# Order of the first chunk's weight traffic, quotients and last inverse in a recurrent layer on eight cores

**Profile.** One profiled execution on the slowest core, in us unless ns is written; L12 is line 12 of the kernel. 1 busy time (PEld: TensorE's weight loads), 2 busy tenths in 40 slices (PEclk: granted clock), 3 DMA queues, 4 the chain that ended last, 5 costly groups with the idle time before them and its releaser, 6 DMA issues.

```text
span 3016.3 us, 43283 instructions; the slowest of 8 cores (3003.1 to 3016.3 us)
## 1 busy us (share of the span) xinstructions
PE 2855.7 (95%) x14086; PEld 1274.1 (42%) x14086; DVE 1962.5 (65%) x2814; ACT 1454.2 (48%) x1903; POOL 50.4 (2%) x80
## 2 busy tenths in 40 slices
PE   3555999999999999999999999999999999999999
PEld 1222444444444444444444444444444444444444
DVE  6787577483857748485674848567483856748382
ACT  1566173552726356272634627264462726446271
POOL 1001110000000000000000000000000000000000
PEclk9777999999999999999999999999999999999999
DMA  9674783433525243352524335152433515344341
GB/s 249 181 224 149 159 210 95 146 114 102 157 74 161 84 144 116 101 161 68 161 86 144 116 99 168 61 163 92 132 124 98 171 53 164 96 124 117 97 120 46
DMA packets 191036, 386.51 MB, mean 128 GB/s; under 512 B 21089, under 2 KB 21218, under 8 KB 190818
## 3 DMA queue, kind: packets, MB, share of 16 engines
q1 hardware_dynamic: 176450, 346.25, 37.5%
q0 software_dynamic: 10064, 20.72, 4.1%
q10 hardware_dynamic: 4304, 16.78, 1.7%
HBM read 350.89 MB, written 48.23 MB: 132 GB/s over the span
## 4 chain that ended last, share of the span: by engine, by line
PE 88%; DMA 4%; DVE 3%; SPq 2%; issue 2%; ACT 1%; POOL 0%; DVEq 0%; ACTq 0%; POOLq 0%
PE PA L367 28%; PE PA L348 27%; PE PV L431 7%; PE PK L306 7%; PE PA L306 7%; PE PV L306 7%; DMA xg<-w_wpj 2%; SPq L1103 2%; DMA stg<-w_wfc 1%; PE PA L354 1%; PE PA L413 1%; PE PA L376 1%; PE PA L316 1%; PE PK L298 1%; DVE pm L653 1%
## 5 line engine op out<-in xcount | busy, mean ns | idle before, releaser
L348 PE MATMUL PA<-xn_ct,ring 128*128 128x512 bf16 x4096 | 924.0, 383 | 59.5 <-DVE ring L706 56.1
L367 PE MATMUL PA<-wpj,h 128*128 128x512 bf16 x4000 | 883.9, 379 | 0.5 <-ACT h L900 0.5
L348 PEld LDWEIGHTS PA<-xn_ct,ring 128*128 128x128 bf16 x4096 | 401.1, 98 | 562.4 <-issue 83.7
L367 PEld LDWEIGHTS PA<-wpj,h 128*128 128x128 bf16 x4000 | 390.0, 98 | 476.0 <-issue 8.8
L865 ACT ACTIVATE xg<-PA,scl 128x512 f32<-128x512 f32 x128 | 86.3, 686 | 761.5 <-PE PA L376 752.5
L635 DVE TENSOR_TENSOR xg<-xg,PV 128x512 f32<-128x512 f32 x128 | 87.9, 687 | 440.4 <-PE PV L431 353.3
L580 DVE TENSOR_TENSOR_SCAN ext<-vw,ext,PK 128x512 f32<-128x512 f32 x128 | 164.0, 1281 | 303.7 <-PE PK L306 285.0
L900 ACT ACTIVATE h<-PA,vec,scl 128x512 bf16<-128x512 f32 x512 | 356.6, 776 | 1.6
L900 ACT ACT_TABLE_LOAD x128 | 164.2, 1283 | 237.1 <-PE PA L354 236.1
L306 PE MATMUL PA<-xr,ring 128*128 128x512 bf16 x1024 | 225.2, 381 | 24.2 <-DVE xr L552 24.2
L306 PE MATMUL PK<-xk,ring 128*128 128x512 bf16 x1024 | 243.2, 380 | 0.0
(11 more groups left out here) (111 smaller groups left out, 2397.5 us busy)
## 6 DMA issues: line engine op xcount, KB each, us to landing
ring<-wfc_s SPq DMA_DIRECT2D x480, 256.0 KB, 2.9
xg<-xd SPq DMA_DIRECT2D x128, 256.0 KB, 2.8
y<-xg SPq DMA_DIRECT2D x128, 256.0 KB, 2.0
xld<-xd SPq DMA_DIRECT2D x62, 512.0 KB, 4.3
ring<-wr_s SPq DMA_DIRECT2D x112, 256.0 KB, 4.9
ring<-wk_s SPq DMA_DIRECT2D x112, 256.0 KB, 2.9
ring<-wv_s SPq DMA_DIRECT2D x112, 256.0 KB, 2.9
stg<-w_wfc SPq DMA_DIRECT2D x8, 2048.0 KB, 41.8
```

Source lines behind the costliest of these rows:

```text
L348: t = e.matmul(p, w[:, cb * 128:(cb + 1) * 128], xn_ct[:, o:o + 512], start=(cb == 0), stop=False)
L367: e.matmul(p, h[:, fb * 512 + tb * 128:fb * 512 + (tb + 1) * 128], wpj[:, o:o + 512], start=(fb == 0), stop=False)
```

**Starting point.**

| what | value |
|---|---|
| time, median of 3 | 3011.47 us (3011.41 to 3013.53) |
| profiled execution, its own time | 3018.07 us |
| its span (slowest core; all cores) | 3016.3 us (3003.1 to 3016.3) |
| busy share PE / DVE / ACT | 95% / 65% / 48% |
| last fc piece (`stg<-w_wfc`) lands, chain of waits | 53.15 + 38.30 us |
| first output product on the chain | 314.27 us |

**Reference program.**

```python
xn = layernorm(x)                        # x: 16 x 4096 x 1024
# recurrent half: mixes of xn with its predecessor in time
k, v, r = xk @ Wk.T, xv @ Wv.T, xr @ Wr.T
s = (sigmoid(r) * wkv(decay, first, k, v)) @ Wo.T    # wkv: scan along time
# feed-forward half: weights rounded to 8 bits, scale = max|W| / 127, plus LoRA
h = gelu(xn @ fq(W_fc).T + b_fc + 2 * (xn @ A_fc.T) @ B_fc.T)
f = h @ fq(W_proj).T + b_proj + 2 * (h @ A_proj.T) @ B_proj.T
x = x + s * silu(f)
```

**Change tried.** Seven places, nearly all in chunk 0. ScalarE asks for the passing pair ahead of the staying proj piece, takes a step's quotients ahead of its gelus, and the last inverse ahead of the four turned copies; TensorE's second `magnitude` therefore waits for those copies (they read the PSUM bank that it writes). VectorE reduces the passing pair last in a step. GpSimd's queue holds the casts of k and v from the second step on until all eight fc maxima are taken. SyncE's queue writes the receive weights' bf16 copies between the last four stores of chunk 0, two after each, and no longer at the start of chunk 1.

```diff
 magnitude(m), TensorE
                     if m == 1:
                         e.wait_ge(v_e1, 8)
                         e.wait_ge(v_bv, 8)
+                        e.wait_ge(a_T, 8)
 VectorE, step s of chunk 0
                     if s < 7:
                         for fb in range(4 * s + 4, 4 * s + 8):
                             round_fc(fb)
-                    if s < 6:
-                        largest_transit(s)
                     if s >= 2:
                         largest_proj(s - 1)
...
                         stats(1, 2)
                         stats(1, 3)
+                    if s < 6:
+                        largest_transit(s)
 ScalarE, step db of chunk 0
                         inverse(0, db - 1)
                         terms(0, db)
-                        stage_proj(db)
                         if db < 6:
                             pass_pair(db)
+                        stage_proj(db)
                     if db == 2 or db == 5:
                         deviation(1, db // 3)
-                    for fb in range(4 * db, 4 * db + 4):
-                        gelu(0, fb)
                     if db < 6:
                         for fb in range(4 * db + 8, 4 * db + 12):
                             quotient_fc(fb)
+                    for fb in range(4 * db, 4 * db + 4):
+                        gelu(0, fb)
+                inverse(0, 7)
                 for tb in range(4):
                     turned(1, tb)
-                inverse(0, 7)
 GpSimd
                 for db in range(8):
+                    if db == 1:
+
+                        e.wait_ge(v_pm, 8)
                     cast_slab(slab_k(0, db), w_wk, db)
                     cast_slab(slab_v(0, db), w_wv, db)
 SyncE
                         for s in range(RING):
                             e.wait_ge(q_st[s], kept(NSLAB + s))
-                        for db in range(8):
-                            keep_cast(slab_r(1, db), wr_s, db)
...
                         if 8 * i + g + 3 < 8 * NCH:
                             fetch_rest(8 * i + g + 3)
+                        if i == 0 and g >= 4:
+                            for db in (2 * g - 8, 2 * g - 7):
+                                keep_cast(slab_r(1, db), wr_s, db)
```

**Estimate beforehand.** Only chunk 0 can move, bounded by the path to the first output product, since TensorE runs without gaps from about 375 us. Gains of 4.0 + 12.0 + 7.7 + 3.0 = 26.7 us, taken as 24.5, give 2987 us; range 2980 to 2997.

**After the run.** Run time went down by 0.62%.

The changed kernel takes 2993.39 us (median of four, 2992.76 to 2994.05) against 3011.47 us: 18.1 us less, ratio 0.9938 with a 95% interval of 0.9918 to 0.9957. The prediction said 2987 us.

What follows compares the result with a forecast made beforehand.

Steps and rivals of the forecast that it cites:

- The ramp: Chunk 0's start, until the last fc weight piece lands: without the two casts it comes about 4.0 us sooner.
- The middle steps: Six chunk 0 steps paced by VectorE: its waits for the passing pair go, 12.0 us, nearly all on the path.
- the gelu order: Quotients ahead of gelus in the six middle steps: gains nothing, as ScalarE is idle 5 to 8 us in each.
- The end of the stage: Last inverse ahead of the four turned copies: maximum near 264.5 us, transpose from 272.36 to about 264.7, 7.7 us gained.
- The receive weights' copies: Copies to HBM asked for sooner: spare at most TensorE's 3.0 us wait for chunk 1's first fc slab.
- The sum: All four gains, 4.0 + 12.0 + 7.7 + 3.0 = 26.7 us, taken as 24.5 us.
- new waits in the six steps: Some of the 26.7 us is lost as the six steps want the same transfers in less time; 24.5 taken.
- The feared loss: Early copies to HBM hold SyncE's queue with chunk 0's stores and residual fetches: some 30 us slip, about 3017 us; slower 0.03.

Runs made afterwards that it cites:

- both halves: Changed kernel with the passing pair again asked for behind the staying proj piece and again reduced ahead of the proj reduction; 3000.06 us, ratio 0.9962.

**Why the prediction was right in direction and 6 us too low.**

**What made the kernel faster.** The 18.1 us (3011.47 to 2993.39) come nearly all from chunk 0, and the largest part from VectorE no longer waiting for the passing proj pairs. With the pair again asked for second and reduced ahead of the proj reduction, and all else as changed, the kernel took 3000.06 us: 6.7 us are given back, VectorE waits again 7.2 us for the pairs (mean of the cores), and the steps of chunk 0, from the last fc reduction to the last step's first scan, take 149.8 us instead of 142.0. It is the later reduction that suffices: with only the order of asking undone, the time stayed at 2993.85 us and the wait at 0.9 us. The casts that now wait let the last fc piece land 2.8 us sooner (2995.61 us without that wait), and the earlier inverse brings the proj maximum 3.1 us forward (2994.95 us with the inverse last); these two times lie within 2.3 us of the changed kernel's, so the two figures rest on the traces.

**The ramp: forecast 4.0 us, 2.8 shown.** The forecast divided the 1.05 MB that two held casts read by the 265 GB/s of the full DMA system. Leaving the hold out moved the last fc reduction from 86.1 to 88.9 us. The mechanism held, and the size was too large. One reason is the rate: the 265 GB/s count a cast by the 256 KB that it writes, while the 1.05 MB count what it reads; at the 302 GB/s that the eight cores show there without the two casts it would be 3.5 us, an estimate. The rest is open. The two traces lie 4.9 us apart there; the other 2.1 lie between two executions of the same program up to there.

**The middle steps: forecast 12.0 us, 7.7 shown.** The forecast took the whole wait for the pairs off the path, and said that VectorE sets the pace and that the gelu order gains nothing. All three held: the wait went to zero, no new one took its place in these steps, and with the gelus again ahead of the quotients (and the receive weights' copies again in chunk 1) the steps took 142.1 us. What was too large was the wait itself. The 12.0 us came from the slowest core of an execution that took 3018.07 us where the timed ones took 3011.47; over the eight cores of the same trace the wait was 6.4 to 12.0 us, 8.5 in the mean, and undoing both halves cost 7.7 us in these steps.

**The end of the stage: forecast 7.7 us, 3.1 shown.** This step failed. The forecast said that once the inverse is early, the tail and the last proj reduction follow the reduction before it directly. That would start the last reduction near 261 us of the trace of before (the maximum at 264.5 less the reduction's 3.35), and assumed that the last proj piece lies ready, as it did when VectorE came late. In the changed kernel VectorE is ready for it at 243.2 us and waits 4.0 us, because the piece, asked for at 231.05 us, takes 16.1 us to land beside the refetches of the passing pairs (DMA share 1.00 and 0.99 in 225 to 245 us). With these refetches held until the last maximum is taken the pieces land in 6.2 us, the wait is gone, and the kernel takes 2988.08 us, 5.3 us less than the changed one. Against that run the kernel with the inverse last, which waits for no piece either, has its maximum 6.8 us later (252.6 and 245.8 us), so the forecast's size was nearly right for the inverse and the transfer behind it was left out. Part of this stood in the trace of before: there the piece, beside the same refetches, took 14.9 us and landed at 263.4 us, some 2 us behind the forecast's start of the reduction. The Trainium skill's page "DMA: Bandwidth & Descriptors" says, in "Queues, rings and completion order", that each DMA engine goes round between the queues that have work, packet by packet. The trace agrees that queues share the engines (ScalarE's piece took 16.1 us beside GpSimd's refetches and 6.2 us without them); the turns by packet are not to be seen in it.

**The receive weights' copies: forecast at most 3.0 us, about 1 shown.** TensorE's wait for the first fc slab of chunk 1 went from a mean of 1.4 us to none. Put back together with the quotients' order, it returned with 1.0 us, and the time stayed at 2993.36 us. The 3.0 us were again the slowest core's.

**The sum.** 4.0 + 12.0 + 7.7 + 3.0 = 26.7 us fits the two traces' slowest cores (25.3 us apart) and not the times: it was read from the slowest core of an execution that took 6.6 us more than the median. The forecast took 2.2 us off for new waits in the six steps; none came there, and the new wait of 3.4 us (mean) came behind them. That the allowance covered part of it is luck.

The single steps shown, 2.8 + 7.7 + 3.1 + 1.0 = 14.6 us, leave some 3.5 of the 18.1 us; added up by their times alone, the runs with one part undone give back some 10 us. Part of that is that steps overlap: with the pair's order undone the wait for the last piece shrinks too, from 3.4 to 1.9 us, so each single undoing shows less than its part did. Counted by waits the traces leave less open: between the last fc reduction and the proj maximum VectorE lost its waits for the pairs (8.5 us) and for the last inverse (7.1) and got one of 3.4, which makes 12.2 of the 12.8 us gained there (means). No run undoes two of the large parts together, so how the times add up stays open.

**The feared loss did not come.** The forecast named early copies that hold the stores of chunk 0 as the strongest way to a slower kernel. With these copies early, 100.1 us pass from the proj maximum to chunk 1's first fc product, against 101.0 before.

**What to carry to other kernels.**

When a wait is taken away from an engine, look at each thing it uses next and ask when that landed, not only whether it was waited for before: here VectorE came to the last proj piece 12 us after it was asked for instead of 20, and a transfer that took 12 to 15 us before and 14 to 16 us after was no longer in time. Try to keep a transfer that is on the path from sharing the DMA engines with one that is needed only some 25 us later; holding the later ones cost nothing that could be measured here and gave 5.3 us. A wait read from the slowest core of one profiled execution was too large here (12.0 us, where undoing the part cost 7.7): where that execution is longer than the timed ones, take the mean of all cores.

**What the hardware showed beside that.**

A DMA that casts is listed by what it writes but seems to fill the engines by more: the two held casts read 512 KB each and are listed with 256 KB. In core 7, at DMA shares of 1.02 in 60 to 80 us, 304 GB/s are shown in the changed kernel, and with the two casts put back there 280:

```profile
60.00:80.00 20.00, 12.17 (x57) 5.30 (x55) 12.87 (x4) 2.98 (x5) 1.06 (x2) 0.89 1.02 280
```

Over all eight cores the means are 302 and 280 GB/s. The 22 GB/s over 20 us are 0.44 MB, near the 0.52 MB that the list leaves out. But the kernel before, whose program is the same up to there as that with the casts put back, shows 270 GB/s in the mean, so part of such a difference lies between executions. GB/s at full share is no fixed rate here, and the source of a cast is the safer measure of its cost: the two casts cost 2.8 us, which at 302 GB/s are 0.85 MB (an estimate), nearer to the 1.05 MB read than to the 0.52 MB written.
